# Two-layer hybrid model: load order at two block changes, and Toeplitz groups in four shorter transfers

**Profiler page.** One profiled execution on the slowest core, in us unless ns is written; L12 is line 12 of the kernel. 1 busy time (PEld: TensorE's weight loads), 2 busy tenths in 40 slices (PEclk: granted clock), 3 DMA queues, 4 the chain that ended last, 5 costly groups with the idle time before them and its releaser, 6 DMA issues. The chain is left out here.

```text
span 1593.6 us, 39634 instructions
## 1 busy us (share of the span) xinstructions
PE 1451.5 (91%) x12324; PEld 1267.1 (80%) x12325; DVE 1003.2 (63%) x2278; ACT 649.1 (41%) x1413; POOL 470.8 (30%) x708
## 2 busy tenths in 40 slices
PE   0899999999999999999994999664899999999898
PEld 0688888888888888888884888553799999998787
DVE  3788778788788887887872688211344444444356
ACT  1344445445354444544542223111344444444365
POOL 1312122122221221222211177671133333333332
PEclk9999999999999999999997999899899999999999
DMA  7223233332333333323325234999411111111186
GB/s 262 54 78 91 73 89 86 86 89 74 91 93 79 86 79 91 94 73 91 84 77 169 75 119 137 360 363 275 140 47 47 47 50 47 47 48 48 35 243 180
DMA packets 180978, 175.11 MB, mean 110 GB/s; under 512 B 25687, under 2 KB 155482, under 8 KB 180698
## 3 DMA queue, kind: packets, MB, share of 16 engines
q1 hardware_dynamic: 148754, 135.32, 30.1%
q10 hardware_dynamic: 23736, 21.70, 4.3%
q0 software_dynamic: 8448, 17.58, 3.1%
HBM read 84.45 MB, written 48.12 MB: 83 GB/s over the span
## 5 line engine op out<-in xcount | busy, mean ns | idle before, releaser
L751 DVE TENSOR_TENSOR probs<-bank_s,decay 128x768 f32<-128x768 f32 x256 | 235.8, 952 | 7.1 <-PE bank_s L518 6.4
L1378 POOL DMA_INDIRECT scratch_shares<-slot_result,slot_home x136 | 130.2, 958 | 297.4 <-DVE slot_home L1354 292.4
L518 PE MATMUL bank_s<-q_roped,k_roped 64*128 64x256 f32 (+1 forms) x2048 | 205.2, 340 | 5.7 <-DVE q_roped L762 5.7
L518 PEld LDWEIGHTS bank_s<-q_roped,k_roped 64*128 64x128 f32 x2048 | 168.5, 189 | 36.4 <-issue 8.4
L530 PE MATMUL bank_av<-probs,v_rows 128*64 128x256 f32 (+1 forms) x2048 | 194.7, 332 | 0.2 <-ACT attn_outT L644 0.2
L640 ACT ACTIVATE head_rows<-bank_q 128x512 f32<-128x512 f32 x160 | 95.7, 598 | 200.1 <-PE bank_q L497 195.7
L1357 DVE TENSOR_TENSOR slot_rowsT_low<-bank_rowsT,slot_rowsT_high 128x128 fp32r<-128x128 f32 x136 | 39.7, 292 | 208.3 <-ACT slot_rowsT_high L1333 208.3
L530 PEld LDWEIGHTS bank_av<-probs,v_rows 128*64 128x64 f32 x2048 | 126.8, 136 | 53.1 <-issue 0.4
L1329 ACT ACTIVATE silu_a<-bank_a 128x448 f32<-128x448 f32 x136 | 74.0, 544 | 220.1 <-PE bank_g L1286 220.1
L962 POOL DMA_INDIRECT scratch_slot_in<-h_rows,slot_of_choice x128 | 127.9, 999 | 85.1 <-DVE slot_of_choice L1110 46.4
L1308 PE MATMUL bank_result<-w2T,hiddenT 112*128 x1088 | 145.8, 277 | 5.7 <-issue 5.4
(11 more groups left out here) (264 smaller groups left out, 3216.8 us busy)
## 6 DMA issues: line engine op xcount, KB each, us to landing
head_turned<-head_rows SPq DMA_DIRECT2D x640, 64.0 KB, 2.0
toeplitz<-scratch_kpad SPq DMA_DIRECT2D x24, 1024.0 KB, 10.8
scratch_slot_in<-zero_rows SPq DMA_DIRECT2D x34, 264.0 KB, 3.0
slot_rows<-scratch_slot_in SPq DMA_DIRECT2D x136, 66.0 KB, 1.9
taps_then_toeplitz<-scratch_kpad SPq DMA_DIRECT2D x8, 1024.0 KB, 11.4
expert_shares<-scratch_shares SPq DMA_DIRECT2D x32, 256.0 KB, 4.1
scratch_x2T<-x2T SPq DMA_DIRECT2D x32, 128.0 KB, 1.8
scratch_x2T_high<-x2T_back_high SPq DMA_DIRECT2D x32, 128.0 KB, 1.8
```

Source lines behind the costliest of these rows:

```text
L518: last = t.matmul(bank_s[j][:, h, c * S:c * S + S - c * P], kf[par][r, u // 2, c * P:(c + 1) * P], qs[u][r, j, c * P:S], start=True, stop= ...
L751: v.tensor_tensor(pp[u % 2][:, j], bank_s[j][:, :, 0:SCW], decay[:, 2 * u + j], ALU.mult).then_inc(mask_ready, 1)
L1378: g.indirect_dma_start(d["shares"], bass.IndirectOffsetOnAxis(ap=home[at][:, 0:1], axis=0), orow[ring][:], None).then_inc(stored[ring], 16)
```

**Old kernel.**

- median of 3 runs: 1593.69 us (1591.01 to 1597.82)
- profiled execution, its own time: 1595.42 us
- span in the profile: 1593.6 us
- TensorE busy: 1451.5 us (91%)
- VectorE busy: 1003.2 us (63%)
- ScalarE busy: 649.1 us (41%)
- GpSimd busy: 470.8 us (30%)
- DMA, mean over the span: 110 GB/s

**Computes.**

```python
x = x + L0_attn(xn, ...) + L0_ffn(xn, ...)       # xn = layernorm(x), x: (32, 256, 128)
xn = layernorm(x)
x = x + L1_attn(xn, ...) + L1_ffn(xn, ...)
# L1_attn, for L = 256 positions and 256 channels:
x, z = split(einsum('bld,ed->bel', xn, W_in))
x = silu(conv4(x) + conv_b)
y = irfft(rfft(x, n=2*L) * rfft(k, n=2*L))[..., :L] + x * D   # causal convolution with k
return einsum('bhl,dh->bld', y * silu(z), W_out)
# L1_ffn: h = rms_norm(xn); the two best of softmax(h @ gate_w.T), rescaled to sum 1
out = sum over chosen e of weight_e * (silu(h @ w1[e].T) * (h @ w3[e].T)) @ w2[e].T
return xn + out
```

**Change tried.** At the end of layer 0 the last three clears move to the iteration of the second sequence. In the routing block the second sequence's input is loaded ahead of the constants, and the expert weights are issued once the first two inputs have landed. From the fifth group on, a Toeplitz group is loaded in four transfers of 32 partitions each; these leave out the columns that hold only zeros in all their rows (96, 64, 32 and 0 of 256), where the first four groups have put zeros into the tiles. In the expert block w2 is issued after the first rows and constants have landed, and the mixer's inputs by ScalarE after the step m = 2 of its loop.

```diff
                 sp.wait_ge(xres_ready, b)
...
-                clear((b - 1) * share, share)
+                if isinstance(b, int) and b == 1:
+                    for first in range((B - 1) * share, SLOT_TILES, share):
+                        clear(first, share)
+                if not isinstance(b, int) or b < B:
+                    clear((b - 1) * share, share)
 
             iterations(sp, body)
-            for first in range(B * share, SLOT_TILES, share):
-                clear(first, share)
             sp.wait_ge(s_zeroed, 16 * (SLOT_TILES // share))
...
-        RING = 4
+        RING, PART = 4, 32
...
             load(0, 0)
+            load(1, 1)
             for dst, src in consts:
                 sp.dma_start(dst, src).then_inc(s_in, 16)
-            load(1, 1)
...
                 reach(sp, y_done, g - RING + 1)
-                rows = bass.AP(d["kpad"].tensor, g * (GB * (P + S)) + 1, [[1, P], [P + S, GB], [1, S]])
-                sp.dma_start(tt[turn], rows).then_inc(t_loaded[turn], 16)
+                if isinstance(g, int):
+                    rows = bass.AP(d["kpad"].tensor, g * (GB * (P + S)) + 1, [[1, P], [P + S, GB], [1, S]])
+                    sp.dma_start(tt[turn], rows).then_inc(t_loaded[turn], 16)
+                    return
+                for first in range(0, P, PART):
+                    zero = P - PART - first
+                    rows = bass.AP(d["kpad"].tensor, g * (GB * (P + S)) + 1 + first + zero, [[1, PART], [P + S, GB], [1, S - zero]])
+                    sp.dma_start(tt[turn][first:first + PART, :, zero:S], rows).then_inc(t_loaded[turn], 16)
...
-                pe.wait_ge(t_loaded[turn], 4 * (g - turn) + 16)
+                pe.wait_ge(t_loaded[turn], 4 * (P // PART) * (g - turn) + 16)
...
         def _(act):
+            for loaded in xp_loaded:
+                act.wait_ge(loaded, 32)
             for k, name in enumerate(("w1T", "w3T")):
                 act.dma_start(raw[:, :, k, :], d[name]).then_inc(raw_loaded, 16)
...
             a = nc.scalar
+            act.wait_ge(s_in, 32)
+            for loaded in row_loaded[0:2]:
+                act.wait_ge(loaded, 16)
             act.dma_start(w2[:], d["w2T"]).then_inc(s_w2, 16)
-            for dst, src in ((w["wz"][:], d["W_zT"]), (w["wout"][:], d["W_outT"]), (w["ident_mixer"][:], d["ident"])):
-                act.dma_start(dst, src).then_inc(s_mixer, 16)
-            for q in range(4):
-                here = slice(q * B // 4, (q + 1) * B // 4)
-                act.dma_start(w["x2T_all"][:, here, :], d["x2T"][here].rearrange("b p t -> p b t")).then_inc(s_mixer, 16)
+
+            def load_mixer():
+                for dst, src in ((w["wz"][:], d["W_zT"]), (w["wout"][:], d["W_outT"]), (w["ident_mixer"][:], d["ident"])):
+                    act.dma_start(dst, src).then_inc(s_mixer, 16)
+                for q in range(4):
+                    here = slice(q * B // 4, (q + 1) * B // 4)
+                    act.dma_start(w["x2T_all"][:, here, :], d["x2T"][here].rearrange("b p t -> p b t")).then_inc(s_mixer, 16)
...
+                if isinstance(m, int) and m == 2:
+                    load_mixer()
```

**After the run.** Run time went up by 0.51%.

The changed kernel took 1602.40 us (median of 20 runs, 1593.95 to 1608.08) against 1594.15 us (1590.65 to 1597.82) of the kernel before: a ratio of 1.0051, with a 95% interval of 1.0041 to 1.0061. It is half a per cent slower, where 1571.5 us and a range of 1561 to 1585 us had been predicted.

The account below looks back on a forecast made before the run. The prediction took the DMA engines to set the Toeplitz stage's pace and summed 11 us there, 5 us at the first block change and 6 us at the second to 22 us off 1593.7, giving 1571.5 us, range 1561 to 1585.

Parts of the forecast that it names:

- 11 us in the Toeplitz stage: Toeplitz loads: 18.75% of columns left out in 28 of 32 groups, 15.8 us by bytes alone, taken as 11 us.
- 5 us at the first block change: First block change: x1 store some 2.5 us earlier, first projection about 3 us earlier, later inputs meeting the weights; 5 us counted.
- 6 us at the second: Second block change: ScalarE takes the transpose 11 us earlier, issues inside the loop give back perhaps half; 6 us counted.
- the DMA engines set the pace of the stage: Toeplitz stage: DMA share 1.08 and 1.05, TensorE busy 12 to 14 of 20 us, a group 3.3 or about 3.0 us.
- the four parts move their bytes at the old rate: Toeplitz loads: 15.8 us by bytes alone, reduced to 11 us for shorter rows and four completions instead of one.
- The way to the other side: Toeplitz loads: four 32-row transfers spread worse over DMA engines, 4.2 us a group instead of 3.3, 1608 us; slower 0.05.

**Why the prediction was wrong.**

The predicted gain of 22 us was made of 11 us in the Toeplitz stage, 5 us at the first block change and 6 us at the second. (Off 1593.7 us that is 1571.7 and not 1571.5 us, which changes nothing.) The step that failed is the 11 us of the stage: in the profile the stage took 14.2 us more, 117.4 in place of 103.2 us. The block changes came out nearly as said, and the kernel became 8.3 us slower.

**The main cause.** Each of the four transfers of a Toeplitz group writes only 32 of the 128 partitions, and such a transfer moves at about two thirds of the rate of one that writes all 128. With the new order of loads kept and the groups loaded whole as before, the kernel took 1585.9 us; with the four parts it took 1602.4 us, so the parts cost 16.5 us although they carry 19% fewer bytes. With four parts of 32 partitions and full rows it took 1633.0 us (4.99 us for a group, 210 GB/s), with four parts of 128 partitions, the same number of transfers and the same bytes and row length, 1585.7 us (3.37 us, 311 GB/s).

**Right: the DMA engines set the pace of the stage.** TensorE was busy for 12 to 14 of 20 us before the change, and every kernel's stage followed its transfers. The granted clock also fell, to means of 0.79 to 0.91 in the three windows from 1020 to 1080 us of the changed kernel, a mix of its two levels, 2.4 and 1.2 GHz. That isn't the cause: TensorE was busy for only 12 to 13 of 20 us there, and from 1080 to 1100 us the clock was 1.00 and the DMA engines still moved only 244 GB/s, where they had moved 340.

**Wrong: that the four parts move their bytes at the old rate.** The prediction turned 18.75% fewer bytes into 15.8 us by bytes, and took 11 us "since shorter rows and four completions instead of one eat a part". Neither eats anything that shows. One transfer of 128 partitions with rows of 832 bytes (it leaves out values that the last 80 partitions need) took 2.76 us a group and 1568.1 us in all, 17.8 us below the kernel with whole groups, so fewer bytes alone do pay; four transfers of 128 partitions instead of one left the time at 1585.7 us. What was not priced into the sum was the span of partitions: the change's 832 KB took 3.82 us a group, at 223 GB/s, where the old 1,024 KB took 3.33 us at 315 GB/s.

**The way to the other side was seen and given 5%.** It said that four transfers over 32 rows spread worse over the DMA engines, at 4.2 us a group and 1608 us. A group measured 3.82 us and the kernel 1602.4 us. The direction was right, the reason not as worded: the engines were no less busy, at a share of 1.11 where it was 1.08, and moved about a quarter fewer bytes per second. So the share before the change could not rule this way out. The Trainium skill's page "DMA: Bandwidth & Descriptors", section "Rules for kernel authors", advises against two transfers to disjoint halves of the partitions and for one of 128. The trace agrees: two halves of 64 took 5.16 us a group, the slowest of all.

**Nearly right: the block changes.** With the order of loads alone the kernel gained 8.0 us, where 11 us were counted. At the first block change 5 us were counted; in the profile of that run the first group was copied out 3.4 us earlier, of which layer 0 gave about 1 (in the profile of the whole change 7.9 us, of which layer 0 gave about 2). Counted from the last store of layer 0 the gain was 2.3 to 6.0 us over the seven kernels with this order. At the second, 11 us earlier and half of it given back, 6 us in all, were counted: the changed kernel's first results were scattered 11.2 us sooner relative to the end of the stage, 6.0 us were given back, 4.9 of them right behind the issues that held ScalarE for 6.15 us, and 5.2 us stayed. The mechanism was right at both, and their sum was 3 us too large.

**What stays open.** With two transfers of 64 partitions for a group, 0 to 63 and 64 to 127, the kernel took 1636.4 us, no less than the 1633.0 us with four of 32; with partitions 32 to 95 in one transfer and the two outer quarters in two more it took 1622.2 us. So it matters which partitions a transfer covers. By the estimate made beforehand, with the middle transfer at the full rate, the gain would have been 28 us and not 14. In the one profile the gain shows at the start of the stage (287 GB/s against 262 with the two halves) and is gone by its middle (261 against 263), and none of the runs says why. Each cut by partitions also changes which rows of DRAM a transfer reads, so the runs alone do not show that the limit lies on the side that is written.

**What to carry to other kernels.**

Cut a transfer along its free axis rather than along its partitions: four transfers of 128 partitions cost nothing here, four of 32 cost 1.6 us for each MB. A saving of bytes that needs narrow transfers has to beat a rate of 223 instead of 315 GB/s, so by these rates it would have had to leave out 29% of the bytes (1 - 223/315), not 19%, only to break even. A transfer of all 128 partitions could leave out nothing in this kernel, as the last 32 have no column that holds only zeros. A late issue of big loads inside a loop gives part of its gain back, since the engine that issues them is held: here 4.9 of 11.2 us.

**What the runs showed of the hardware that was not expected.**

- Groups loaded in transfers of 64 partitions (0 to 63, 64 to 127) came at 203 GB/s, in transfers of 32 at 210 and of 128 at 315.
- The DMA share does not show this: it was 1.08 at 361 GB/s and 1.11 at 260 GB/s.
- Rows of 832 bytes moved as fast as rows of 1,024: 309 and 314 GB/s of Toeplitz data.
- Four issues of 1 MB each held ScalarE for 13.12 us with 2.1 MB queued ahead of them, and for 6.15 us with 0.3 MB ahead.
